# Four weight loads of a decoder layer issued by ScalarE, and w_pk next to x

### What is the reference?

```python
x = x + _L0_attn_ref(_layernorm(x), P_q, P_k, P_v, P_o)
#   Q, K, V = x @ P_q, P_k, P_v per head; logits = Q K^T * 8, causal; key_weights = softmax(logits)
#   o = einsum('bhmm,bhmv->bhmv', key_weights, V)      # only the diagonal weight of each row
#   y = einsum('bhmv,hdv->bmd', o, P_o)
x = x + _L0_xattn_ref(_layernorm(x), ctx, ctx, Wq, bq, Wk, bk, Wv, bv, Wo, bo, gamma, beta)
#   softmax((q k^T) / 8) v @ Wo + bo + residual, then LayerNorm with gamma and beta
x = x + _L0_ffn_ref(_layernorm(x), w_gate, w_up, w_down)   # int32 weights / 127, silu(gate) * up
```

### What does the change do?

ScalarE's program issues the loads of w_pq, w_po, w_wq and w_wk before all else. SyncE issues the others, w_pk directly behind x, the mask behind w_pk, the context behind w_pv. Who waits for which load stays as it was.

```diff
             load(x_got, x_in[:, :, :], x.rearrange("(t p) d -> p t d", p=P))
+            load(pk_got, w_pk[:, :], pk)
             load(mask_got, mask_in[:, :], mask)
-            load(pk_got, w_pk[:, :], pk)
-            load(pq_got, w_pq[:, :], pq)
-            load(ctx_got, ctx_raw[:, 0:SK], ctx_t)
             load(bias_got, bq_c[:, :], bq_t)
             load(bias_got, bk_c[:, :], bk_t)
             load(bias_got, bv_c[:, :], bv_t)
             load(pv_got, w_pv[:, :], pv)
+            load(ctx_got, ctx_raw[:, 0:SK], ctx_t)
             load(wo_got, w_wo[:, :, :], wo.rearrange("(c p) d -> p c d", p=P))
             load(wv_got, w_wv[:, :, :], wv_t)
-            load(po_got, w_po[:, :, :], po.rearrange("(c p) d -> p c d", p=P))
             load(keys_got, keys_raw[:, 0:FT, :], ctx_k[0:FT * P].rearrange("(i p) d -> p i d", p=P))
             load(keys_got, keys_raw[0:KL, FT, :], ctx_k[FT * P:SK])
-            load(wq_got, w_wq[:, :], wq)
-            load(wk_got, w_wk[:, :, :], wk_t)
...
+
+            def load(s, dst, src):
+                act.dma_start(dst, src).then_inc(s, 16)
+
+            load(pq_got, w_pq[:, :], pq)
+            load(po_got, w_po[:, :, :], po.rearrange("(c p) d -> p c d", p=P))
+            load(wq_got, w_wq[:, :], wq)
+            load(wk_got, w_wk[:, :, :], wk_t)
 
             act.wait_ge(mask_got, 16)
```

### Where does the old version spend its time?

One profiled execution on the slowest core, in us unless ns is written; L12 is line 12 of the kernel. 1 busy time (PEld: TensorE's weight loads), 2 busy tenths in 40 slices (PEclk: granted clock), 3 DMA queues, 4 the chain that ended last, 5 costly groups with the idle time before them and its releaser, 6 DMA issues.

```text
span 165.7 us, 3648 instructions; the slowest of 8 cores (162.2 to 165.7 us)
## 1 busy us (share of the span) xinstructions
PE 152.2 (92%) x1059; PEld 133.9 (81%) x1059; DVE 111.2 (67%) x284; ACT 96.5 (58%) x272; POOL 28.2 (17%) x39
## 2 busy tenths in 40 slices
PE   3559999998698899999999999999999999999874
PEld 3359777767597687999999999999999999999443
DVE  0345863343987886888977977977977877845532
ACT  0534875323618678677677668668659659664001
POOL 2241678002998200000000000000000000000110
PEclk9965996559999999999999999999999999999999
DMA  4889988100000000000000000000000000000000
GB/s 76 235 285 298 276 213 241 51 0 0 4 0 0 0 0 4 2 0 6 0 0 0 6 0 0 4 0 2 4 0 2 0 4 0 0 4 0 2 0 16
DMA packets 6848, 7.18 MB, mean 43 GB/s; under 512 B 749, under 2 KB 5934, under 8 KB 6830
## 3 DMA queue, kind: packets, MB, share of 16 engines
q1 hardware_dynamic: 6830, 6.96, 15.1%
HBM read 6.89 MB, written 0.07 MB: 42 GB/s over the span
## 4 chain that ended last, share of the span: by engine, by line
PE 80%; DVE 6%; DMA 4%; issue 4%; ACT 2%; POOL 1%; SPq 1%; DVEq 0%; ACTq 0%; POOLq 0%
PE ps_zy L590 19%; PE ps_t L580 14%; PE ps_s L567 7%; PE ps_s L571 7%; PE ps_s L568 7%; DMA w_pq<-in_pq 4%; PE ps_s L590 3%; PE ps_t L413 2%; PE ps_t L478 2%; PE ps_zy L616 2%; PE ps_t L468 2%; PE ps_zy L448 1%; PE ps_s L506 1%; PE ps_s L448 1%; ACT probs L831 1%
## 5 line engine op out<-in xcount | busy, mean ns | idle before, releaser
L842 ACT ACTIVATE pt_hi<-ps_t 128x512 fp32r<-128x512 f32 x64 | 33.1, 517 | 26.3 <-PE ps_t L580 25.3
L1050 DVE TENSOR_REDUCE mx<-ps_s 128x1 f32<-128x288 f32 (+1 forms) x64 | 35.4, 571 | 14.4 <-PE ps_s L571 14.3
L1078 DVE TENSOR_TENSOR pt_lo<-ps_t,pt_hi 128x512 fp32r<-128x512 f32 x64 | 36.3, 583 | 3.7 <-ACT pt_hi L842 3.5
L831 ACT ACTIVATE probs<-ps_s,ebias 128x512 f32<-128x512 f32 (+1 forms) x64 | 37.7, 593 | 0.7 <-DVE ebias L1069 0.6
L580 PE MATMUL ps_t<-ident,probs 128*128 128x128 f32 (+1 forms) x208 | 33.4, 273 | 0.4 <-ACT probs L831 0.4
L580 PEld LDWEIGHTS ps_t<-ident,probs 128*128 128x128 f32 (+1 forms) x208 | 24.8, 140 | 3.7 <-issue 1.1
L567 PE MATMUL ps_s<-ctx_hi,qf_hi 128*128 128x288 f32 (+1 forms) x64 | 25.9, 404 | 0.9 <-ACT probs L831 0.9
L590 PE MATMUL ps_zy<-pt_hi,keys_hi 128*128 128x256 f32 (+1 forms) x91 | 26.3, 289 | 0.0
L590 PE MATMUL ps_zy<-pt_lo,keys_hi 128*128 128x256 f32 (+1 forms) x91 | 26.0, 286 | 0.0
L590 PE MATMUL ps_zy<-pt_hi,keys_lo 128*128 128x256 f32 (+1 forms) x91 | 25.4, 280 | 0.0
L571 PE MATMUL ps_s<-ctx_hi,qf_lo 128*128 128x288 f32 (+1 forms) x64 | 22.2, 347 | 1.5 <-DVE qf_lo L1035 1.5
(11 more groups left out here) (192 smaller groups left out, 243.0 us busy)
## 6 DMA issues: line engine op xcount, KB each, us to landing
ctx_raw<-in_ctx_t SPq DMA_DIRECT2D x1, 800.5 KB, 9.4
keys_raw<-in_ctx_k SPq DMA_DIRECT2D x1, 768.0 KB
w_pk<-in_pk SPq DMA_DIRECT2D x1, 512.0 KB, 5.8
w_pq<-in_pq SPq DMA_DIRECT2D x1, 512.0 KB, 7.2
w_pv<-in_pv SPq DMA_DIRECT2D x1, 512.0 KB, 9.0
w_wo<-in_wo SPq DMA_DIRECT2D x1, 512.0 KB, 10.9
w_wv<-in_wv_t SPq DMA_DIRECT2D x1, 512.0 KB, 11.3
w_po<-in_po SPq DMA_DIRECT2D x1, 512.0 KB, 11.1
```

Of the source, the lines that this page charges most:

```text
L831: act.activation(probs[:, u % 2, CUTS[c]:CUTS[c + 1]], ps_s[:, c, 0:w], ACT.Exp, bias=ebias[:, u:u + 1], scale=TEMP, accum_out=sums[:, u, ...
L842: act.activation(hi, src, ACT.Copy).then_inc(pthi_done, 1)
L1050: return dve.tensor_reduce(mx[:, u, c:c + 1], ps_s[:, c, 0:chunk_width(c)], AX.X, ALU.max)
L1078: dve.tensor_tensor(lo, src, hi.bitcast(F32), ALU.subtract).then_inc(ptlo_done, 1)
```

### How fast was the old version?

| | |
|---|---|
| time, median of 3 runs | 167.63 us |
| span of the profiled execution, slowest core | 165.7 us |
| all 8 cores, span | 162.2 to 165.7 us |
| TensorE matmul busy | 152.2 us (92%) |
| VectorE, ScalarE, GpSimd busy | 111.2, 96.5, 28.2 us |
| read from HBM | 6.89 MB |
| chain that ended last: PE, DMA | 80%, 4% |

### Faster or slower?

Slower: a run takes 3.0% more time than it did.

The changed kernel takes 173.37 us, the median of 4 runs (171.46 to 175.18), against 167.81 us for the kernel before beside it (4 runs). The ratio is 1.0298, with a 95% interval from 1.0238 to 1.0358: about 5.0 us slower, far outside the range that was forecast. The ratio leaves out the 175.18, which counts as a slow execution; with it the medians lie 5.6 us apart. The profiled execution took 173.51 us, so its profile shows some 6 us.

The account below looks back on a forecast made before the run. TensorE was taken to bound almost the whole kernel, with its start bound by arrivals. Only the mask's gate at the start counted: +0.6 us on 167.6 gave 168.2 us, range 166.7 to 169.7.

Parts of the forecast that it names:

- The direction: Whole kernel: slower, with chance 0.55, against 0.27 for faster and 0.18 for the same.
- the gate: TensorE's start: the mask matmul needs mask_b, ready at 10.2 us, so query products start near 10.55 instead of 9.98.
- the key products would be ready in time behind the query products: After the query products: the key products' inputs are ready at 13.0 us, before the query products end at 14.3.
- the steps from the landed mask to the query products: Start: ScalarE's table load of 1.28 us and activations of 0.72, then the mask matmul, before the query products.
- they have slack: Later weights: the chain of waits names no other transfer, so their loads add nothing to the +0.6 us.
- the mask lands at 8.2 us: Loads at the start: mask about last of four transfers, 1.31 MB from about 3.3 us at some 270 GB/s, 4.9 us.
- A smaller miss: x: Load of x beside w_pq: may land a microsecond or two later; its transposed copy, now starting at 6.56, has room.
- The other side: Start: two queues fill partly idle engines, mask lands near 7.2, products start at 9.5, 167.1 us; faster had chance 0.27.

### Why was the prediction wrong?

The forecast was 168.2 us, slower by 0.6, in a range up to 169.7; measured were 173.37 us, about 5.0 more than before. The direction and the gate were right; the size was not. The main cause is that the mask, third on SyncE's queue, landed at 9.3 to 14.0 us instead of 4.3 to 5.4, most of all because w_po, w_wq and w_wk, three loads of 512 KB first used after 30 us, stood on ScalarE's queue and were transferred beside it.

**What was right.** TensorE's program holds the first mask matmul ahead of the query products, and mask_b is made on ScalarE only after the mask has landed. The prediction said that this gate would take over from w_pq, and it did: TensorE idled 6.65 us for mask_b, and the query products started at 16.61 us instead of 9.98. It also said that the key products would be ready in time behind the query products; they were (xs_lo, the rest of the turned x that they wait for, ended at 17.63 + 1.09 = 18.72, the query products at 20.23), so only the gate at the start counted. And it counted the steps from the landed mask to the query products with 1.28 + 0.72 us and a matmul, 2.35 us in all; they took 16.61 - 14.00 = 2.6. Of the other loads it said that they have slack, and the last 122 us of both kernels are indeed alike.

**The step that failed: the mask lands at 8.2 us.** It landed at 9.3 to 14.0, by core. The estimate took the four transfers that the start needs (x, w_pk, the mask and w_pq, 1,280 KB), let them run from 3.3 us at 270 GB/s, and counted nothing else. The rate was right: the changed kernel moved 259 to 292 GB/s between 4 and 17 us. Two things were wrong. First, the last of these four lands later than that even without a backlog: in the kernel before, the last of the same four, w_pq, landed at 8.8 to 9.8 us, and with w_pq alone on ScalarE's queue the mask landed at 8.6 to 10.1. Second, and more, the bytes. ScalarE's queue goes on with w_po, w_wq and w_wk once w_pq is through, 1.5 MB of which nothing was used before 30.7 us in the kernel before, and the DMA engines serve it beside SyncE's queue. When the mask's last packet ended, at 12.61 us on the slowest core, 2.7 MB had started. Before, on one queue, 316 KB had, only what was issued earlier and a little of what stood behind. The mean of the 8 cores' landings was 9.35 us with w_pq alone on the second queue and 11.46 with all four.

**A smaller miss: x.** It was to land a microsecond or two later, and its turned copy to have room. It landed at 6.1 to 8.2 us instead of 3.2 to 3.9. In the changed kernel this is hidden behind the later mask, but with w_pq alone on ScalarE's queue and the mask early, x led the chain of the slowest core.

**The main cause, by runs.** The backlog of ScalarE's queue makes the loss, more than the order on SyncE's or w_pq's own place. With ScalarE's queue holding w_pq alone and the rest of the change kept, the kernel took 169.47 us against 167.21 (1.0125), and the full change 1.0298: the three late weights cost about 1.7%, or 2.9 us of the 5.0, and the mask was usable at 8.7 to 10.2 us without them and at 9.4 to 14.1 with them. With the mask ahead of w_pk they cost more, 2.2% (1.0285 against 1.0062). The order alone, all loads on one queue, cost 0.5% (168.2 against 167.21). w_pq alone on ScalarE's queue with the mask ahead of w_pk cost 0.6% (168.42 against 167.50), where the chain starts with x: it took 6.47 us to land instead of 2.1 to 2.8.

**Why mending the order does not help.** With the mask back ahead of w_pk and all four loads still on ScalarE's queue, the kernel took 171.88 us, no better. The mask was usable at 6.4 to 8.7 us, but w_pk landed as late as 15.26, and the key products stood waiting. The prediction named the mask as the one at risk; of the mask and w_pk it is whichever stands last.

**How the backlog acts.** The first packets behind w_pq count, and long ones hold the mask most. With w_wq and w_wk behind w_pq (packets of 4,096 bytes, 159 ns each) the mask was usable at 11.5 to 14.2 us and the ratio was 1.0315; with w_po behind w_pq (512 bytes, 27 ns) it was 9.5 to 12.7 and 1.0244. The first of these has twice the bytes behind w_pq, but the bytes alone do not part them: in the second, on six of the 8 cores, the mask was through before its queue had run out (826 to 938 of 1,024 KB started). No run made the two backlogs equal in bytes. The Trainium skill, "DMA: Bandwidth & Descriptors", section "Queues, rings and completion order", says that each DMA engine goes round between the queues for which it has work, a packet at a time, and that such a packet holds several descriptors. The runs agree on the taking of turns: in the first of these two kernels 1,532 KB of ScalarE's queue had started before the mask's last packet ended at 13.54 us. How much one turn holds, no run here shows. The same page, section "Issuing engines are not separate DMA queues", says that issuing from several engines only saves time in issuing. The trace agrees: w_pq was issued at 1.05 us instead of 2.53, and between 4 and 17 us the rate was 259 to 292 GB/s against 235 to 298 before.

**The other side.** The prediction's strongest way to a faster kernel was that two queues fill engines that stood partly idle, so that the mask lands near 7.2. On the slowest cores the first 4 us did fill somewhat, 116 GB/s against 76, and the next 4 moved 259 against 235; but it was w_pq that came earlier by it, at 6.0 us instead of 9.74, and not the mask.

**What stays open.** A transfer is done when its slowest share is. On the slowest core 90% of the mask's packets had ended by 8.86 us and the last at 12.61; in the kernel before these were 3.33 and 4.56. On this core the tail parts a landing near 9.5 from one at 14.0. The landing is told by 16 signals, and they show the same: on that core 15 had come by 9.52 us, and the last at 14.00, 1.4 us behind the last packet. So on the slowest core a single share made 4.5 us of the wait. On the other cores the last came 0.0 to 1.5 us behind the 15th, and even so the mask landed there at 9.3 to 12.2 us. Which of the 16 DMA engines fell behind, and why that one, the records do not tell, and no run tried it.

### What carries over to other kernels?

A second queue gave no second set of DMA engines here: what it holds is moved beside what the first queue still has, however unimportant it is. So put on it at most what is needed as early as the heads of the first, and let the late weights queue up behind the early ones. Even w_pq alone there gained nothing in these runs (1.0062 at best). To estimate a landing, count the bytes of both queues, not those ahead in its own, hold the sum against a landing that the trace already has, and add a tail for the slowest share. And ask of each early load what chain hangs on it: here the 128 KB of the mask, with 2.6 us of work behind them, held the start while the 512 KB of w_pk had long landed.

### What did the runs show of the hardware?

- One place further back in the issue order, with a second queue at work beside it, made the 128 KB of the mask take 12.0 us from issue to landing on the slowest core, against 3.4 before.
- w_pq issued together with x delayed x: from 2.1 to 2.8 us to 5.0 to 7.1 on the 8 cores, though x was first on its queue. x moves in packets of 512 bytes, w_pq in packets of 4,096.
- Two packets of 128 can set a landing: on the slowest core of the changed kernel the last two of the mask ended at 12.54 and 12.61 us, and the one before them at 9.35.
- What stands first on the second queue counts, not only how much: 1,024 KB in packets of 4,096 bytes behind w_pq brought half of the mask's packets in at 9.1 to 10.5 us, and 1,536 KB that begin with 512 KB in packets of 512 bytes at 7.4 to 8.8.
